# Cutting the loads of the last FFN layer into nine pieces between weight tiles, and moving two tiles' operand sums to VectorE, in an attention and gated FFN kernel

**Trace summary.** How to read it: one execution, slowest core, us unless ns; L and a number is a source line. 1 busy time by engine, 2 the same in 40 slices (tenths; PEclk the granted TensorE clock), 3 DMA queues, 4 the chain that set the end, 5 groups by cost and what they waited for, 6 DMA issues and landing times.

```text
span 3065.2 us, 67954 instructions; the slowest of 8 cores (3029.0 to 3065.2 us)
## 1 busy us (share of the span) xinstructions
PE 2905.7 (95%) x25218; PEld 2084.5 (68%) x25218; DVE 1155.5 (38%) x2888; ACT 1218.6 (40%) x1223; POOL 827.6 (27%) x652
## 2 busy tenths in 40 slices
PE   4868988999999999999999999999999999999999
PEld 2434544478888844688888744688788844888885
DVE  3544534322222245433333354333233355333334
ACT  2235533334444414455555335566566511111110
POOL 3879983978878700000000000000000000000000
PEclk8889999999999999999999999999999999999999
DMA  9798895578888863456556743455555462455555
GB/s 256 204 179 237 209 183 151 164 199 236 236 218 228 233 197 113 119 164 158 151 159 157 204 151 97 128 158 156 150 159 154 127 206 76 135 151 150 152 152 179
DMA packets 331007, 523.69 MB, mean 171 GB/s; under 512 B 30784, under 2 KB 141632, under 8 KB 330688
## 3 DMA queue, kind: packets, MB, share of 16 engines
q1 hardware_dynamic: 289984, 422.73, 50.6%
q0 software_dynamic: 20736, 75.51, 8.0%
q10 hardware_dynamic: 19968, 21.10, 3.6%
HBM read 443.59 MB, written 75.63 MB: 169 GB/s over the span
## 4 chain that ended last, share of the span: by engine, by line
PE 87%; DMA 5%; DVE 2%; SPq 2%; issue 2%; ACT 2%; POOL 1%; ACTq 0%; DVEq 0%; POOLq 0%
PE pf L1507 51%; PE pf L1526 14%; PE pf L1563 6%; PE psc L1431 5%; PE pav L1404 4%; PE pf L1485 3%; PE pf L1490 3%; DMA ring<-yc 1%; SPq L1182 1%; DMA k_sp<-kst 1%; DMA qb<-q_sp 1%; DMA q_sp<-ring 1%; PE pt L1452 1%; DMA vb<-v_sp 1%; ACT xn_tm L1953 0%
## 5 line engine op out<-in xcount | busy, mean ns | idle before, releaser
L1507 PE MATMUL pf<-opnd,ring 128*128 128x256 bf16 x14336 | 1608.4, 273 | 8.1 <-POOL opnd L1347 6.4
L1507 PEld LDWEIGHTS pf<-opnd,ring 128*128 128x128 fp8e4 x14336 | 1384.6, 98 | 251.3 <-issue 92.2
L1928 ACT ACTIVATE ptb<-psc,mb 128x2048 bf16<-128x2048 f32 x192 | 377.7, 1967 | 298.4 <-PE psc L1431 297.4
L1526 PE MATMUL pf<-xn_fm,ring 128*128 128x512 bf16 x2048 | 455.8, 380 | 5.2 <-DVE th L1792 3.9
L1526 PEld LDWEIGHTS pf<-xn_fm,ring 128*128 128x128 fp8e4 x2048 | 195.0, 98 | 257.3 <-issue 32.5
L1933 ACT ACTIVATE ptb<-psc,mb 128x1024 bf16<-128x1024 f32 (+3 forms) x256 | 192.8, 791 | 227.4 <-PE psc L1431 220.3
L1563 PE MATMUL pf<-ring,opnd 128*128 128x512 fp8e4 x896 | 201.8, 386 | 18.7 <-DMA ring<-yc 17.5
L1404 PEld LDWEIGHTS pav<-vb,ptb 128*128 128x128 bf16 x4352 | 179.8, 98 | 44.6 <-issue 20.3
L2038 ACT ACTIVATE opnd<-cc,c_sh 128x512 bf16<-128x512 f32 x128 | 92.4, 722 | 294.3 <-DVE cc L1836 293.2
L1404 PE MATMUL pav<-vb,ptb 128*128 128x65 bf16 x4352 | 191.5, 194 | 14.5 <-DVE ptb L1654 5.7
L1490 PE MATMUL pf<-xn_fm,wqk_bf 128*128 128x256 bf16 (+1 forms) x1024 | 198.7, 343 | 2.1 <-DVE xn_fm L1609 2.1
(11 more groups left out here) (90 smaller groups left out, 2116.5 us busy)
## 6 DMA issues: line engine op xcount, KB each, us to landing
ring<-hc SPq DMA_DIRECT2D x512, 256.0 KB, 3.7
ring<-hq SPq DMA_DIRECT2D x384, 256.0 KB, 3.6
qin<-hq POOLq DMA_DIRECT2D x64, 512.0 KB, 7.5
hc<-qsum POOLq DMA_DIRECT2D x64, 512.0 KB, 5.7
ring<-w SPq DMA_DIRECT2D x128, 256.0 KB, 2.9
ring<-yc SPq DMA_DIRECT2D x64, 256.0 KB, 4.6
xbuf<-x_kv ACTq DMA_DIRECT2D x24, 512.0 KB, 8.7
ring<-yq SPq DMA_DIRECT2D x48, 256.0 KB, 3.8
```

Source lines behind the costliest of these rows:

```text
L1507: ins = g.matmul(pf[n % 3][:, 0:256], ring[r % NS][:, k * 128:(k + 1) * 128], opnd[:, slot(m, k), :], start=(k == 0), stop=(k == 15))
L1526: ins = g.matmul(pf[n % 3][:], ring[r % NS][:, (j * 8 + ic) * 128:(j * 8 + ic + 1) * 128], xn_fm0[:, ic, :], start=(ic == 0), stop=(ic == 7))
L1928: g.activation(buf[:], psc[:], AF.Exp, scale=0.125, bias=bias).then_inc(s_exp, 1)
```

**Timings so far.**

| what | value |
|---|---|
| median of 3 runs | 3095.65 us (3092.44 to 3528.09) |
| profiled execution, span of the slowest core | 3065.2 us |
| spans of the 8 cores | 3029.0 to 3065.2 us |
| PE busy | 2905.7 us (95%) |
| DVE, ACT, POOL busy | 38%, 40%, 27% |
| matmuls of the last layer (L1563), 896 | 201.8 us busy |
| PE idle before L1563 | 18.7 us, of it 17.5 us for ring<-yc |
| PE idle before the hidden layers (L1507) | 8.1 us, of it 6.4 us for POOL opnd L1347 |
| DMA issues ring<-yc | 64 of 256 KB, 4.6 us to landing |

**Reference program.**

```python
x = x + attention(layernorm(x), Wqk, bqk, Wv, bv)      # causal, 16 heads of 64, sequence 4096
h = silu(ln(x) @ w1.T * s1) * (ln(x) @ w2.T * s2)      # 1024 -> 4096
h = gelu(h @ h1.T * sh1)                               # 4096 -> 4096
h = gelu(h @ h2.T * sh2)                               # 4096 -> 4096
x = x + h @ w3.T * s3                                  # 4096 -> 1024
```

**Change tried.** The one load of next tokens becomes four, one for each tile of 128 tokens, each with a semaphore of its own. The nine loads no longer stand together: tokens 0 and 1 follow ring tile 264, tokens 2 tile 265, tokens 3 tile 266, the scales tile 267, and residual tiles 0 to 3 the tiles 268 to 271. As ring tiles wait for the matmul groups that free their slots, the loads behind them start in steps as well. In block 0 the operand sums of the last two tiles of each layer (k = 14 and 15) are made by VectorE, and a second semaphore counts them.

```diff
--- before.py
+++ after.py
@@ -986,7 +986,7 @@
     s_x2o = [sem(f"x2o{i}") for i in range(NXS)]
     s_ring = [sem(f"ring{i}") for i in range(NS)]
     s_yin = sem("yin")
-    s_xln = sem("xln")
+    s_xln = [sem(f"xln{t}") for t in range(4)]
     s_out = sem("out")
     s_qin = [sem(f"qin{i}") for i in range(2)]
     s_qout = [sem(f"qout{i}") for i in range(2)]
@@ -1014,6 +1014,7 @@
     s_th = sem("th")
     s_gel = sem("gel")
     s_cmb = sem("cmb")
+    s_cmd = sem("cmd")
     s_qs = sem("qs")
     s_ps = sem("ps")
     s_dv = sem("dv")
@@ -1077,6 +1078,16 @@
         if o < 256:
             return GA + b * G_BLK + G_W12 + o - 32
         return GA + b * G_BLK + G_W12 + 2 * G_H + (o - 256) // 4 * 2 + 1
+
+    def pool_sums(u):
+
+        return sum(1 for v in range(u) if v % 16 < 14)
+
+    def wait_sums(g, u):
+
+        g.wait_ge(s_cmb, pool_sums(min(u, 48)))
+        if u - pool_sums(min(u, 48)) > 0:
+            g.wait_ge(s_cmd, u - pool_sums(min(u, 48)))
 
     FIRST_Q = 34
     N_QJOB = 72
@@ -1310,12 +1321,17 @@
                     for j in range(NXS):
                         last = max(p for p in range(8 * (b + 2)) if p % NXS == j)
                         g.wait_ge(s_x2o[j], 16 * (last // NXS + 1))
-                    rows = x2_sp[(b + 1) * 512:(b + 2) * 512, :]
-                    g.dma_start(out=xln[:], in_=rows.rearrange("(t p) d -> p t d", p=128)).then_inc(s_xln, 16)
-                g.dma_start(out=s3b[:], in_=s3_d).then_inc(s_yin, 16)
-                for t in (0, 1, 2, 3):
-                    rows = x2_sp[b * 512 + t * 128:b * 512 + (t + 1) * 128, :]
-                    g.dma_start(out=yt[t][:], in_=rows).then_inc(s_yin, 16)
+            if 256 + NS - 1 <= o < 256 + NS + 7:
+
+                j = o - (256 + NS - 1)
+                for t in ((0, 1), (2,), (3,))[j] if j < 3 and b + 1 < NBLK_D else ():
+                    rows = x2_sp[(b + 1) * 512 + t * 128:(b + 1) * 512 + (t + 1) * 128, :]
+                    g.dma_start(out=xln[:, t, :], in_=rows).then_inc(s_xln[t], 16)
+                if j == 3:
+                    g.dma_start(out=s3b[:], in_=s3_d).then_inc(s_yin, 16)
+                if j >= 4:
+                    rows = x2_sp[b * 512 + (j - 4) * 128:b * 512 + (j - 3) * 128, :]
+                    g.dma_start(out=yt[j - 4][:], in_=rows).then_inc(s_yin, 16)
             if b >= 1 and o == NS + 2:
                 out_stores(b - 1)
         out_stores(NBLK_D - 1)
@@ -1351,10 +1367,11 @@
 
             if FIRST_Q <= j < FIRST_Q + 8:
                 for k in (2 * (j - FIRST_Q), 2 * (j - FIRST_Q) + 1):
-                    g.wait_ge(s_fd, GA + 4 * k + 4)
-                    pair_sums(T0, k)
+                    if k < 14:
+                        g.wait_ge(s_fd, GA + 4 * k + 4)
+                        pair_sums(T0, k)
             P = j - FIRST_Q - 8
-            if 0 <= P < 32:
+            if 0 <= P < 32 and P % 16 < 14:
                 g.wait_ge(s_gel, 2 * P + 2)
                 pair_sums(T[1 - P // 16], P % 16)
 
@@ -1535,12 +1552,12 @@
                     wait_read(g, n1 + i - 3)
                     ring_wait(r1 + i)
                     if i == 0:
-                        g.wait_ge(s_cmb, 48 * b + 16 * layer + 15)
+                        wait_sums(g, 48 * b + 16 * layer + 15)
                     product(n1 + i, r1 + i, opnd, PROD[i][0], 0, 15)
                 for i in range(3):
                     attention(n1 + i)
                     if i == 0:
-                        g.wait_ge(s_cmb, 48 * b + 16 * layer + 16)
+                        wait_sums(g, 48 * b + 16 * layer + 16)
                     product(n1 + i, r1 + i, opnd, PROD[i][0], 15, 16)
                 for i in range(3, 112):
                     attention(n1 + i)
@@ -1557,9 +1574,9 @@
                         if k % 4 == 0 and tp == 0:
                             ring_wait(r)
                         if n == n2 and k == 0:
-                            g.wait_ge(s_cmb, 48 * b + 47)
+                            wait_sums(g, 48 * b + 47)
                         if n == n2 and k == 15:
-                            g.wait_ge(s_cmb, 48 * b + 48)
+                            wait_sums(g, 48 * b + 48)
                         ins = g.matmul(pf[n % 3][:], T0[:, slot(m, k), tp * 128:tp * 128 + 128],
                                        ring[r % NS][:, (k % 4) * 512:(k % 4) * 512 + 512],
                                        start=(k == 0), stop=(k == 15))
@@ -1581,8 +1598,8 @@
             st = stats[n % 2]
             if n < NSEQ + 1:
                 g.wait_ge(s_x[n % 2][t], 16 * (n // 2 + 1))
-            elif t == 0:
-                g.wait_ge(s_xln, 16 * (n - NSEQ))
+            else:
+                g.wait_ge(s_xln[t], 16 * (n - NSEQ))
             g.bn_stats(st[:, t * 12:t * 12 + 6], xb[:, t, 0:512])
             g.bn_stats(st[:, t * 12 + 6:t * 12 + 12], xb[:, t, 512:1024])
 
@@ -1762,7 +1779,7 @@
             g.wait_ge(s_dv, v1)
             v2 = step(g.tensor_tensor(t2, x22, t1, ALU.subtract))
             g.wait_ge(s_dv, v2)
-            g.tensor_tensor(t4, t2, x21, ALU.subtract).then_inc(s_cmb, 1)
+            g.tensor_tensor(t4, t2, x21, ALU.subtract).then_inc(s_cmd, 1)
 
         def quadrant_pair(opnd, half, k):
 
@@ -1795,12 +1812,12 @@
                 g.wait_ge(s_fd, n + 1)
                 row = k + 16 * half
                 if b == 0 and half == 0 and k >= 2:
-                    g.wait_ge(s_cmb, k - 1)
+                    wait_sums(g, k - 1)
                 g.scalar_tensor_tensor(quadrant_pair(T0, half, k),
                                        pf[(n + 1) % 3][:].rearrange("p (h q) -> p h q", h=2), s12[:, row:row + 1],
                                        ga[:].rearrange("p (h q) -> p h q", h=2), ALU.mult, ALU.mult
                                        ).then_inc(s_fd, 1)
-                if half == 1 and b >= 1:
+                if half == 1 and (b >= 1 or k >= 14):
                     g.wait_ge(s_fd, n + 2)
                     sums(T0, k)
             for pr in range(32):
@@ -1822,7 +1839,7 @@
                 attention(n + 2)
                 g.wait_ge(s_fmm, n + 3)
                 g.tensor_tensor(u2[:], m1s[:], bank[2], ALU.add).then_inc(s_fd, 1)
-                if k >= 1 and b >= 1:
+                if k >= 1 and (b >= 1 or k == 15):
 
                     g.wait_ge(s_gel, 2 * P)
                     sums(T[1 - layer], k - 1)
@@ -1842,7 +1859,7 @@
                 g.wait_ge(s_fmm, n + 7)
                 g.wait_ge(s_dv, v3)
                 g.tensor_tensor(c21, u2[:], bank[6], ALU.subtract).then_inc(s_fd, 1)
-                if k == 15 and b >= 1:
+                if k == 15:
                     g.wait_ge(s_gel, 2 * P + 2)
                     sums(T[1 - layer], k)
             n2 = n0 + G_W12 + 2 * G_H
@@ -2034,7 +2051,7 @@
             c = cc[P % 2]
             g.wait_ge(s_fd, first + 5)
             if k >= 2:
-                g.wait_ge(s_cmb, P // 32 * 48 + 16 + P % 32 - 1)
+                wait_sums(g, P // 32 * 48 + 16 + P % 32 - 1)
             g.activation(opnd[:, slot(0, k):113 + k % 2:112 + k % 2 - slot(0, k), :],
                          c[:, 0, :].rearrange("p (h q) -> p h q", h=2), AF.Gelu, scale=sc[:, k:k + 1]).then_inc(s_gel, 1)
             g.wait_ge(s_fd, first + 7)
```

**Forecast.** The prediction took TensorE to bound the kernel, so only its idle time and slow stretches could be won: 23 + 8.5 - 4 is about 27 us, giving 3068 us, with a range of 3055 to 3088.

**After the run.** Run time stayed within half a per cent, down by 0.48%.

The kernel takes 3069.35 us with the change, against 3084.2 us before (medians of 22 runs each). The ratio is 0.9952, with a 95% interval of 0.9929 to 0.9975: about 15 us less (3084.2 x 0.0048), or 8 to 22 us. Every ratio in this document compares only runs in which neither half of the chip was slowed by a lower granted clock; the medians are of all runs. The kernel before had stood at 3095.65 us when the prediction was made, so part of the match between 3068 us forecast and 3069 us measured is luck. The size of the change is the fairer measure: 27 us forecast, 15 measured, and 27 lies outside the interval.

What follows compares the result with a forecast made beforehand.

Steps and rivals of the forecast that it cites:

- the third product's tiles would land in time: Last layer, third product: 2 MB of tokens and 1 MB of weights land in about 16 us, so its ring-tile wait goes.
- tiles 269 to 271 of the fourth would be tight: Last layer, fourth product: tiles between residual tiles come every 2.4 to 3 us, where one is wanted every 0.9 us.
- the 16 us: Time before the third product ends its first group, enough for 4 MB at 250 to 317 GB/s.
- the size of the loss before: Last layer, three blocks: 17.5 us of ring-tile waits, scaled up for their extra cost to about 23 us to win.
- the wait that stays: Fourth product of the last layer: 1 to 2 us of new wait in each of three blocks, about 4 us in all.
- first term: Ring-tile waits of the last layer in three blocks: about 23 us to win, slow granted clock behind them included.
- 19 us forecast for the loads: Last layer: the 23 us won from ring-tile waits, less 4 us for new waits at the fourth product.
- VectorE's sums: Block 0: sums on VectorE clear three waits for GpSimd, 7.6 us plus about 1 us of clock, 8.5 in the sum.
- VectorE's queue was nearly free: Block 0, at the operand sums: VectorE's queue has room for the small work moved there; no separate size given.
- the forecast price of GpSimd's waits: Block 0: TensorE's three waits for GpSimd's operand sums, 7.6 us and about 1 us of clock, entered as 8.5 us.
- The way to the other side: Wait moves to the fourth product at full size, delaying residual sums and layer norm: 3 us more per block, 3105 us.

**Why the prediction was right in direction and sized too large.**

**The main cause of the 15 us gained (ratio 0.9952) is the new placing of the loads, in nine pieces between the ring tiles.** Before, 4.5 MB of tokens, scales and residuals stood in SyncE's queue ahead of the ring tiles of the last layer's third product, and TensorE waited once in each of three blocks. With the loads in nine pieces those waits shrink. The four last layers took 216.3 and 221.0 us in the mean of the eight cores in the two kernels with the old loads, and 210.5, 208.2 and 207.8 in three with the new ones placed as in the change: 218.7 against 208.8, about 10 us, where one execution differs from the next by up to 5. With the loads changed alone the kernel took 0.9942 of the time before (interval 0.9904 to 0.9979), with the sums changed alone 1.0019 (0.9982 to 1.0057). The change both cuts the loads and sends most of them later; no run sent them later in one piece, so which of the two counts is open.

**The wait was read rightly, and moved where the prediction looked for it.** It said that the third product's tiles would land in time, and that tiles 269 to 271 of the fourth would be tight. Both came, the first nearly: the time lost at the third product fell from 14.9 to 1.5 us, and at the fourth it rose from 0.9 to 8.3 us. Lost is the time above the normal 3.455 us between VectorE's successive reads of TensorE's groups, here and below in blocks 0 to 2 and, where no core is named, in the mean of the eight cores. Of what was left at the third product the forecast had nothing: 1.3 us of wait, at its last tile, 267. It reckoned there with 250 to 317 GB/s, where the two stretches that it cites show 317 and 230; at 230 the 16 us still bring 3.7 MB for the 3 MB that it needed.

**The first step that was off is the size of the loss before.** The sum put it at 23 us, from one core, the slowest of the profile, with 17.5 us of waits. That is what that core lost (23.2 us). But the eight cores waited 13.1, 17.5, 12.3, 7.9, 12.7, 7.7, 6.5 and 7.7 us, 10.7 on the mean, and lost 14.9 us. In the profile after the change another core is the slowest (core 2), and it lost 18.4 us in the two products where it had lost 16.9 before, so the first one's full loss can't be won. A term for a kernel on eight cores has to be taken from all of them.

**The second is the price of the wait that stays.** The prediction allowed 1 to 2 us of new wait in each of three blocks and put it down as 4 us of time. The wait itself came so: 5.9 us at the fourth product, and 4.0 and 4.4 in the two other kernels with this placing. But the time lost there is 8.3 us, and over 9 on five of eight cores. The prediction's own first term had counted the slow clock behind a wait; this one left it out. On core 2 the DMA share is 1.00 at 313 GB/s in the stretch with the waits, and the granted clock is 0.83 in the 10 us behind it, as before. What TensorE waits for there are ring tiles behind residual tiles in the queue: with all four residual tiles moved behind ring tile 272, TensorE's waits at the fourth product fell from 5.9 to 0.1 us, 2.4 us appeared at the fifth, and VectorE waited 10.8 us for the residuals. So of 19 us forecast for the loads about 10 came.

**The third is VectorE's sums: 8.5 us forecast, about 2 measured.** The stage that holds them, from the start of block 0's FFN to its last layer, took 584.3 and 583.7 us with the sums on GpSimd, and 581.4, 582.8 and 581.7 with those of two tiles on VectorE. The prediction said that VectorE's queue was nearly free, and that was so. What failed is that it priced the operations without GpSimd beside them, which sums the weights at the same time. VectorE's timeline of the changed kernel, core 0, for the sums of tiles 14 and 15 before the second hidden layer:

```profile
854.40 4.88 DVE L1777 TENSOR_TENSOR opnd<-opnd 128x256 bf16<-128x256 bf16 x1
859.20 0.28 DVE L1778 TENSOR_TENSOR opnd<-opnd 128x256 bf16<-128x256 bf16 x1
859.40 2.08 DVE L1780 TENSOR_TENSOR opnd<-opnd 128x256 bf16<-128x256 bf16 x1
861.59 0.29 DVE L1782 TENSOR_TENSOR opnd<-opnd 128x256 bf16<-128x256 bf16 x1
866.79 2.69 DVE L1777 TENSOR_TENSOR opnd<-opnd 128x256 bf16<-128x256 bf16 x1 [0.92 <-ACT opnd L2058]
```

And GpSimd's timeline of the same core and time:

```profile
853.18 2.03 POOL L1389 TENSOR_TENSOR qsum<-qin 128x1024 fp8e4<-128x1024 fp8e4 x1
855.14 2.02 POOL L1390 TENSOR_TENSOR qsum<-qin 128x1024 fp8e4<-128x1024 fp8e4 x1
857.11 2.01 POOL L1392 TENSOR_TENSOR qsum<-qsum,qin 128x1024 fp8e4<-128x1024 fp8e4 x1
859.26 2.08 POOL L1394 TENSOR_TENSOR qsum<-qin,qsum 128x1024 fp8e4<-128x1024 fp8e4 x1
```

An operation that takes 0.29 us in blocks 1 to 3 takes 4.88 us here. It starts at 854.40, inside GpSimd's first addition, and ends at 859.28, when the third has ended at 859.12 and the fourth has just begun. The next slow one (859.40, 2.08 us) ends at 861.48, just after GpSimd's fourth (859.26 plus 2.08, so 861.34). Every slow operation of this kind, on all eight cores, ends about 0.15 us after one of GpSimd's additions has ended. Mostly that is the one behind which GpSimd stops for 0.14 us, but not always: on core 2 VectorE got through where two additions follow each other without a pause (VectorE first, then GpSimd):

```profile
841.39 1.37 DVE L1777 TENSOR_TENSOR opnd<-opnd 128x256 bf16<-128x256 bf16 x1
...
840.61 2.00 POOL L1389 TENSOR_TENSOR qsum<-qin 128x1024 fp8e4<-128x1024 fp8e4 x1 [0.52 <-DMA qin<-hq]
842.57 2.05 POOL L1390 TENSOR_TENSOR qsum<-qin 128x1024 fp8e4<-128x1024 fp8e4 x1
```

On core 0 the four sums take 7.5 us instead of 1.1, and the reads of TensorE's banks stand behind them in VectorE's program, so that TensorE waits for those reads as well (2.4 us on core 2). In a run in which GpSimd was held back until the sums were done, five of the six sets took 0.28 to 0.29 us an operation, and the stage fell to 574.9 us: 9.4 us below the kernel before. So the forecast price of GpSimd's waits, 8.5 us, was about right; the change got 2 of it because it moved small operations to an engine that GpSimd can block.

The Trainium skill, "SBUF — State Buffer", section "SBUF: two separate sides", describes this as an exclusive lock on a port pair that VectorE and GpSimd share: a VectorE operation with two SBUF inputs and a GpSimd operation that reads SBUF keep each other out for a whole instruction. This trace agrees: the sums have two SBUF inputs and were stretched from 0.29 us to as much as 4.88 us beside GpSimd's additions, which read SBUF too. At 4.88 us VectorE was kept out for longer than one instruction of GpSimd, which takes 2 us.

**The way to the other side did not come, in the mean.** The prediction's case for 3105 us was that the wait would move to the fourth product at full size and pull the layer norm along. It moved at about half size (8.3 us lost against 14.9), and the last layers got shorter. On single cores it did move at full size, as on core 2 above. Which cores wait long for ring tiles (2.2 to 14.2 us with the change) differs from one profiled kernel to the next; no run here shows why.

**What to carry to other kernels.**

Loads that share a queue with a weight ring are worth sending in pieces between the ring's tiles: here that took away nearly all of the wait at the first tile behind them, and about half of the loss came back at tiles behind the later pieces. A wait that is left costs more than its length where a slow clock stands behind it (5.9 us of wait, 8.3 lost). Before small SBUF operations are moved from GpSimd to VectorE, look at what GpSimd does at that moment: with it at work beside them the move gained 2 us here, with it held back 9. And size a wait on all cores, not on the slowest of one profile.

**What was not expected of the hardware.**

- VectorE's operation of 0.29 us with two SBUF inputs lost more than one turn to GpSimd: it took 4.88 us on core 0, beside GpSimd additions of 2 us of which the first three follow each other without a gap. It ended at the 0.14 us gap between the third and the fourth. On core 2 the same operation got through between the first two, after 1.37 us. What decides who gets a turn is not shown.
- VectorE's operations with one input in PSUM (the banks that TensorE writes) and one in SBUF were not slowed. On core 0 the one at 845.99 us took its usual 0.42 us:

```profile
845.99 0.42 DVE L1856 TENSOR_TENSOR u<-u,pf 128x256 f32<-128x256 f32 x1 [1.26 <-PE pf L1524]
```

It lies wholly inside one of GpSimd's additions, which ended at 846.45 us:

```profile
844.43 2.02 POOL L1390 TENSOR_TENSOR qsum<-qin 128x1024 fp8e4<-128x1024 fp8e4 x1
```
